# Attention scores and the gate's product with c from float32r parts, with the step orders of all engines written anew

## The chip, the cores and the metric

The kernel runs on the 8 cores of one Trainium2 chip. Each core takes 4 of the 32 graphs and all the weights, and the cores exchange nothing. The metric is the device time of the slowest core in microseconds (us). A core has five engines: TensorE (PE, with its weight loads listed apart as PEld), VectorE (DVE), ScalarE (ACT), GpSimd (POOL) and SyncE (SP), which here only issues transfers.

## The reference, cut to what matters

Each graph has 256 nodes with 256 features, and an adjacency matrix. A GAT layer with a residual comes first, then a layer of 8-head attention with a gate and a residual.

```python
h = relu(layernorm(x))                      # first layer: GAT
Wh = h @ W
e = leaky((Wh @ a1)[:, :, None] + (Wh @ a2)[:, None, :])
x = x + leaky(softmax(where(adj > 0, e, -9e15), axis=1) @ Wh)
h = relu(layernorm(x))                      # second layer: 8 heads of 32
q, k, v = h @ Wq.T, h @ Wk.T, h @ Wv.T
scores = where(adj != 0, q @ k.T / sqrt(32), -inf)    # per head
c = softmax(scores) @ v
gate = sigmoid(concat([c, h]) @ Wg.T + bg)
x = x + gate * h + (1 - gate) * c
```

## The kernel before

A core's four graphs (g = 0 to 3) pass through the same steps, interleaved. Rows of 256 nodes or features lie as two tiles of 128 partitions (T = FT = 2). There are eight PSUM banks of 512 float32 columns; `take(k, ...)` on PE (L136) waits until the bank's last content has been read by the engine that consumes it.

Each engine runs one list of step calls, written out by hand: PE L357 to L376, DVE L567 to L587, ACT L718 to L733, POOL L803 to L806, SP L845 to L849. An engine does its calls in that order, and semaphores alone tie the engines together. So a call that waits holds up everything behind it on its engine.

The GAT part of a graph: layer norm on DVE (`statistics`, `normalise`), `feature_transposes` (L165), `products` with W (L185), `sibling_rows` (L201), leaky and exponential on ACT, masked maxima on DVE (`gat_maxima`, L477), `graph_sum` (L210), `residual`.

The attention part: `feature_transposes2` (L219), then `qk_product` and `values` (L147 to L149) from float32r parts. A float32 number is split into a high part, which ACT's copy rounds to float32r, and a low part, the rest; `split_products` adds high x high, high x low and low x high. `qk_out` on ACT (L661) copies q and k from PSUM to `QT` and `KT` in float32.

`scores(o, g, four banks)` (L254) multiplies four heads for each of two row tiles: eight float32 products, each with 32 contraction rows and 256 columns, four of them side by side in four 32-row strips of the array. `score_max` on DVE (L500) takes the masked maxima of one head and so frees its bank; `max_parts`, `max_transposes` (L262) and `max_out` (L671) turn the maxima into rows. `scores_t` (L277, L280, L285) adds mask, minus maximum and the transposed scores in PSUM: sixteen small bf16 products, four float32r ones with `sel`, and eight float32 ones like those of `scores`. Then ACT's `exps` (L677), `tile_sum` on DVE or POOL (L518, L788), `weighted` (L297), `sums` (L310), `inverse_sum` on ACT, `attention_out` on DVE (L527), which writes c to `C`.

The gate: `gate_x` (L329, L147 to L149) uses float32r parts; `gate_c` (L344) multiplies c by the gate's other half of weights `wgc` in float32, 128 rows by 256 columns, four products per graph. `keep_warm` (L157) issues products that nothing reads.

Of the kernel before, what the change touches and what calls it, by code (L numbers as in the profile page):

```python
# [13 lines left out]
def gnn_kernel(nc: bass.Bass, x, adj, adjt, w0, a0, wq, wk, wv, wg, bg, out):  # L14
# [9 lines left out]
    BANKS = 8  # L24
    NEG = -1e30
# [13 lines left out]
    with ctx:  # L39
# [62 lines left out]
        w_hi, w_lo = sems("w_hi", 4), sems("w_lo", 4)  # L102
# [7 lines left out]
        q_mm, k_mm, v_mm, q_out, k_out, v_out = [sem(n) for n in ("q_mm", "k_mm", "v_mm", "q_out", "k_out", "v_out")]  # L110
# [7 lines left out]
        d_made, xc_made = sem("d_made"), sem("xc_made")  # L118
# [14 lines left out]
        def _(pe):  # L133
# [88 lines left out]
            def qk_product(n, g, k):  # L222
# [3 lines left out]
                ps = take(k, ("qk", n, g), (q_out, k_out)[n], g + 1)  # L226
# [38 lines left out]
            def scores_t(o, g, *ks):  # L265
# [12 lines left out]
                for r in range(HG):  # L278
                    d = slice(r * DK, (r + 1) * DK)
                    pe.matmul(ps[r][:, :], sel[d, o, :], NMT[g % 2][d, :].rearrange("p (a n) -> p a n", a=1).broadcast_to([DK, T, N]),  # L280
                              start=False, stop=False)
                for t in range(T):
                    for r in range(HG):
                        d = slice(r * DK, (r + 1) * DK)
                        last = pe.matmul(ps[r][:, t * N:(t + 1) * N], KT[g % 2][d, o, t * P:(t + 1) * P], QT[g % 2][d, o, :],  # L285
                                         start=False, stop=(t == T - 1))
# [50 lines left out]
            def gate_c(g, f=None, tile=None):  # L337

                for half in range(FT) if f is None else (f,):
                    pe.wait_ge(c_out, FT * g + half + 1)  # L340
                    if g == 0 and half == 0:
                        pe.wait_ge(w_in[4], 16)
                    for t in range(T) if tile is None else (tile,):
                        last = pe.matmul(ring["zt", g, t], C[g % 2][:, half, t * P:(t + 1) * P], wgc[:, half, :],  # L344
                                         start=False, stop=(half == FT - 1 and (t + 1) % ring["zn", g] == 0))
# [17 lines left out]
            qk_product(0, 0, 3); sibling_rows(3, 4); qk_product(1, 0, 6); feature_transposes2(1, 7); values(0, 0)
            scores(0, 0, 1, 2, 5, 3); scores(1, 0, 6, 4, 7, 0); qk_product(0, 1, 1); qk_product(1, 1, 2)
            graph_sum(2, 5); values(1, 1); max_transposes(0, 3); scores(0, 1, 6, 2, 4, 7); scores_t(0, 0, 0, 5, 1, 3)
            graph_sum(3, 6); feature_transposes2(2, 2); scores_t(1, 0, 0, 4, 5, 1); scores(1, 1, 3, 7, 6, 2)
            weighted(0, 0, 0); sums(0, 0); values(2, 4); feature_transposes2(3, 3); bias_rows(5); qk_product(0, 2, 7)
            max_transposes(1, 1); weighted(1, 0, 6); sums(1, 0); scores_t(0, 1, 4, 2, 0, 7); qk_product(1, 2, 1)
            scores_t(1, 1, 3, 4, 6, 2); scores(0, 2, 0, 1, 5, 7); qk_product(1, 3, 3); qk_product(0, 3, 4)
            scores(1, 2, 6, 0, 2, 1); scores(0, 3, 3, 5, 7, 4); gate_x(0, 6); gate_c(0); max_transposes(2, 0)  # L370
            scores(1, 3, 2, 1, 3, 5); weighted(0, 1, 0); sums(0, 1); scores_t(0, 2, 7, 6, 4, 2); weighted(1, 1, 1)
# [7 lines left out]
        def _(dve):  # L379
# [140 lines left out]
            def attention_out(o, g):  # L520
# [366 lines left out]
```

## Time and profile before

| | |
|---|---|
| median of 3 runs | 104.88 us (104.42 to 104.96) |
| the profiled execution | 105.59 us, its slowest core's span 103.8 us |
| spans of the 8 cores | 101.9 to 103.8 us |
| PE busy in the slowest core | 95.7 us (92%) |
| DVE, ACT, POOL busy | 75.8, 62.4, 27.4 us |

The median and the profiled execution are times of the whole program; a span runs from a core's first instruction to its last, and is shorter by 1.8 us in the profiled execution. Queries of the trace are of the slowest core, core 4, where nothing else is said.

### The profile page before, as it was taken

To read this page: it belongs to the slowest core of one execution; us is meant where nothing else is said; L and a number is where in the kernel's file an instruction comes from. 1 tells how busy PE (TensorE), PEld (TensorE's weight loads), DVE (VectorE), ACT (ScalarE), POOL (GpSimd) and SP (SyncE) were. 2 spreads that over 40 slices of the span, in tenths; PEclk is the share of its full clock that TensorE was granted. 3 is DMA by queue.
4 is the path that set the end of the run, shared out by engine and by line. 5 is a ranking of instruction groups with operands and counts; after the bars stand their busy time and mean duration, and the time that the engine had idled before them with its cause. 6 is when DMAs were issued, how large, how long until landed. Compare 5 with 4: busy or idle time off the path is not lost.

```text
span 103.8 us, 2745 instructions; the slowest of 8 cores (101.9 to 103.8 us)
## 1 busy us (share of the span) xinstructions
PE 95.7 (92%) x992; PEld 71.9 (69%) x992; DVE 75.8 (73%) x288; ACT 62.4 (60%) x143; POOL 27.4 (26%) x38
## 2 busy tenths in 40 slices
PE   1987998999999999999999999999999999999950
PEld 0335984868897997775976887884569557985930
DVE  1667609999999994969963959999640942779881
ACT  4020589979699545586836874003649759955930
POOL 5000060510000597075300029600000009093040
PEclk9996799999999999999999999999999999999999
DMA  1968999800001112122112000022000000003223
GB/s 47 257 141 219 365 257 246 282 8 0 6 0 28 51 51 56 43 55 53 36 51 56 1 0 0 25 54 53 26 6 0 0 6 0 0 0 111 101 85 124
DMA packets 8464, 7.53 MB, mean 73 GB/s; under 512 B 1281, under 2 KB 8449, under 8 KB 8450
## 3 DMA queue, kind: packets, MB, share of 16 engines
q1 hardware_dynamic: 8306, 7.22, 24.8%
q8 instruction: 8, 0.13, 0.6%
q10 hardware_dynamic: 144, 0.13, 0.4%
q14 instruction: 6, 0.05, 0.2%
HBM read 4.72 MB, written 1.05 MB: 56 GB/s over the span
## 4 chain that ended last, share of the span: by engine, by line
PE 81%; DMA 6%; DVE 5%; ACT 2%; issue 2%; SPq 1%; DVEq 0%
PE bank L147 8%; PE bank L254 8%; PE bank L297 7%; PE bank L149 7%; PE bank L148 7%; PE bank L285 7%; PE bank L344 6%; DMA w0s<-in_w 6%; PE bank L185 6%; PE bank L210 5%; PE bank L280 3%; PE bank L310 3%; PE bank L277 3%; PE bank L354 2%; PE bank L219 2%
## 5 line engine op out<-in xcount | busy, mean ns | idle before, releaser
L500 DVE CUSTOM_DVE_ANT_0 SM<-bank,MN 128x256 f32<-128x256 f32 x64 | 22.9, 417 | 1.4 <-PE bank L254 1.4
L677 ACT ACTIVATE PT<-bank 128x512 f32<-128x512 f32 x32 | 17.0, 600 | 4.5 <-PE bank L285 3.2
L788 POOL TENSOR_TENSOR PA<-PT 128x256 f32<-128x256 f32 x12 | 9.1, 777 | 37.4 <-ACT PT L677 37.3
L518 DVE TENSOR_TENSOR PA<-PT 128x256 f32<-128x256 f32 x20 | 8.8, 471 | 4.9 <-ACT PT L677 4.9
L185 PE MATMUL bank<-w0s,HT 128*128 128x258 f32 (+1 forms) x32 | 9.6, 431 | 1.6 <-DMA w0s<-in_w 1.2
L254 PE MATMUL bank<-KT,QT 32*128 32x256 f32 x128 | 8.8, 393 | 0.2 <-issue 0.2
L185 PEld LDWEIGHTS bank<-w0s,HT 128*128 128x128 f32 x32 | 6.4, 217 | 3.4 <-DMA w0s<-in_w 2.1
L297 PE MATMUL bank<-PT,V 128*32 128x256 f32 x128 | 8.5, 384 | 0.0
L285 PE MATMUL bank<-QT,KT 32*128 32x256 f32 x128 | 8.3, 374 | 0.0
L210 PE MATMUL bank<-WH,E 128*128 128x256 f32 x32 | 7.8, 386 | 0.1
L452 DVE BATCH_NORM_STATS2 bst<-X 128x6 f32<-128x256 f32 x16 | 6.0, 417 | 2.2 <-POOL X L784 1.3
L344 PE MATMUL bank<-wgc,C 128*128 128x256 f32 x32 | 7.6, 379 | 0.0
L157 PE MATMUL bank<-identb 128*128 128x512 bf16 x15 | 5.6, 487 | 2.1 <-POOL identb L744 2.1
L254 PEld LDWEIGHTS bank<-KT,QT 32*128 32x128 f32 x128 | 6.0, 184 | 1.6 <-issue 0.6
L210 PEld LDWEIGHTS bank<-WH,E 128*128 128x128 f32 x32 | 5.7, 189 | 1.9 <-issue 1.2
L771 POOL TENSOR_SCALAR MN<-ADJ 128x512 bf16<-128x512 int32 x2 | 3.9, 1930 | 11.9 <-DMA ADJ<-in_adj 11.8
L285 PEld LDWEIGHTS bank<-QT,KT 32*128 32x128 f32 x128 | 6.2, 184 | 0.6
L616 ACT ACTIVATE HT<-bank 128x512 f32<-128x512 f32 x2 | 1.2, 598 | 8.9 <-PE bank L165 8.9
L344 PEld LDWEIGHTS bank<-wgc,C 128*128 128x128 f32 x32 | 5.8, 190 | 0.6
L297 PEld LDWEIGHTS bank<-PT,V 128*32 128x32 f32 x128 | 3.5, 109 | 3.4 <-issue 1.7
L779 POOL TENSOR_TENSOR WH<-WH,ri 128x512 f32<-128x512 f32 x2 | 2.1, 1043 | 13.9 <-DVE ri L483 13.9
L477 DVE CUSTOM_DVE_ANT_0 E<-E,M 128x256 f32<-128x256 f32 x8 | 3.1, 421 | 3.5 <-ACT E L631 3.4
(125 smaller groups left out, 248.5 us busy)
## 6 DMA issues: line engine op xcount, KB each, us to landing
MR<-M SPq DMA_DIRECT2D x48, 32.0 KB, 1.8
X<-in_x SPq DMA_DIRECT2D x4, 256.0 KB, 5.0
ADJT<-in_adjt SPq DMA_DIRECT2D x4, 256.0 KB, 7.7
ADJ<-in_adj SPq DMA_DIRECT2D x4, 256.0 KB, 8.0
out_dram<-OUT SPq DMA_DIRECT2D x3, 256.0 KB, 2.6
w0s<-in_w SPq DMA_DIRECT2D x1, 256.0 KB, 6.4
raw<-in_wq SPq DMA_DIRECT2D x1, 256.0 KB, 7.8
raw<-in_wk SPq DMA_DIRECT2D x1, 256.0 KB, 7.4
```

The source lines that it names most:

```text
L147: pe.matmul(ps, lh, rh, start=start and n == 0, stop=False)
L148: pe.matmul(ps, lh, rl, start=False, stop=False)
L185: last = pe.matmul(ps[:, 0:n], HT[g % 2][:, f, t * P:(t + 1) * P], w0s[:, f, 0:n], start=(f == 0), stop=(f == FT - 1))
L210: last = pe.matmul(ps[:, t * F:(t + 1) * F], E0[g % 2][:, j, t * P:(t + 1) * P], WH[g % 2][:, j, 0:F], start=(j == 0), stop=(j == T - 1))
L254: last = pe.matmul(ps[r][:, t * N:(t + 1) * N], QT[g % 2][d, o, t * P:(t + 1) * P], KT[g % 2][d, o, :], start=True, stop=True)
L285: last = pe.matmul(ps[r][:, t * N:(t + 1) * N], KT[g % 2][d, o, t * P:(t + 1) * P], QT[g % 2][d, o, :], start=False, stop=(t == T - 1))
L297: last = pe.matmul(ps[r * DK:(r + 1) * DK, 0:N], V[g][:, t, o * P + r * DK:o * P + (r + 1) * DK], PT[HG * o + r][:, t, :], start=(t == 0), ...
L344: last = pe.matmul(ring["zt", g, t], C[g % 2][:, half, t * P:(t + 1) * P], wgc[:, half, :], start=False, stop=(half == FT - 1 and (t + 1) ...
L500: last = dve.tensor_tensor_reduce(out=SM[u][:, t, :], in0=ring["s", u, g][:, t * N:(t + 1) * N], in1=MN[g][:, t, :], scale=-1.0, scalar=BI ...
L518: dve.tensor_tensor(PA[u][:, :], PT[u][:, 0, :], PT[u][:, 1, :], ALU.add).then_inc(p_add[FT * g + u // HG], 1)
L677: act.activation(flat(PT[u][:, :, :]), ring["st", u, g][:, :], ACT.Exp, scale=SCALE).then_inc(p_exp, 1)
L788: pool.tensor_tensor(PA[u][:, :], PT[u][:, 0, :], PT[u][:, 1, :], ALU.add).then_inc(p_add[FT * g + u // HG], 1)
```

## The change

1. `scores` and the last part of `scores_t` take q and k as float32r parts: `QTh`, `KTh` (ACT's `qk_out`) and `QTl`, `KTl` (a new step `qk_low` on DVE, which reads the bank and the high part). The bank of q or k is now freed by `qk_low`, no longer by `qk_out`.
2. `gate_c` takes c as parts `CH` (new `c_high` on ACT) and `CL` (new `c_low` on POOL five times and DVE three times), and `wgc` as `wgch` and `wgcl` (`weights(4)`, once on ACT and once on POOL). Only the last half of the last graph stays float32.
3. `C` is now the GAT's buffer `HR`, and `G` the GAT's `E0`; `SM`, a scratch output that nothing reads, has two buffers where it had eight (`KEPT`). Waits keep these reuses apart.
4. The first `keep_warm` has eight products where it had ten, two more stand behind `vector_rows`, and the one at PE's end is gone.
5. All lists of calls are written anew. Twenty tile sums are on POOL and twelve on DVE, where there were twelve and twenty; POOL also has the residuals of graphs 2 and 3, more masks, and the low parts of `wk`, `wv` and `wgc`; ACT has two of the four `gat_weights_norm`.

```diff
             def scores(o, g, *ks):
...
-                    pe.wait_ge(q_out, g + 1)
-                    pe.wait_ge(k_out, g + 1)
+                    pe.wait_ge(q_low, g + 1)
+                    pe.wait_ge(k_low, g + 1)
...
-                for t in range(T):
-                    for r in range(HG):
-                        d = slice(r * DK, (r + 1) * DK)
-                        last = pe.matmul(ps[r][:, t * N:(t + 1) * N], QT[g % 2][d, o, t * P:(t + 1) * P], KT[g % 2][d, o, :],
-                                         start=True, stop=True)
+                Qh, Ql, Kh, Kl = QTh[g % 2], QTl[g % 2], KTh[g % 2], KTl[g % 2]
+                for t in range(T):
+                    for i, (q, c) in enumerate(((Qh, Kh), (Qh, Kl), (Ql, Kh))):
+                        for r in range(HG):
+                            d = slice(r * DK, (r + 1) * DK)
+                            last = pe.matmul(ps[r][:, t * N:(t + 1) * N], q[d, o, t * P:(t + 1) * P], c[d, o, :],
+                                             start=(i == 0), stop=(i == 2))
...
             def gate_c(g, f=None, tile=None):
 
+                parts = f != FT - 1
                 for half in range(FT) if f is None else (f,):
-                    pe.wait_ge(c_out, FT * g + half + 1)
+                    if parts:
+                        pe.wait_ge(c_lo[g], half + 1 if f is not None else FT)
...
+                        if parts:
+                            last = split_products(ring["zt", g, t], [(CH[g % 2][:, half, q], CL[g % 2][:, half, q], wgch[:, half, :], wgcl[:, half, :])],
+                                                  start=False, stop=done)
...
+            def qk_low(n, g):
+                dve.wait_ge((q_out, k_out)[n], g + 1)
+                hi, lo = ((QTh, QTl), (KTh, KTl))[n]
+                dve.tensor_tensor(flat(lo[g % 2][:, :, :]), ring["qk", n, g][:, :], flat(hi[g % 2][:, :, :]).bitcast(f32),
+                                  ALU.subtract).then_inc((q_low, k_low)[n], 1)
...
+            def c_high(o, g):
+                act.wait_ge(c_out, FT * g + o + 1)
...
+                act.activation(CH[g % 2][:, o, :], C[g % 2][:, o, :], ACT.Copy).then_inc(c_hi, 1)
...
-            keep_warm(10, 0); feature_transposes(0, 0); vector_rows(1); products(0, 0, 2); feature_transposes(1, 3)
+            keep_warm(8, 0); feature_transposes(0, 0); vector_rows(1); keep_warm(2, 2); products(0, 0, 2)
```

PE before, from the last product of `values(0)` through `scores` of graph 0 to the first `qk_product` of graph 1 (a row stands for equal instructions in a line, xN their number; `wvh` is a weight's high part, `H2l` a low part of the normalised features):

```order
L149 MATMUL bank<-wvh,H2l 128x256
L254 MATMUL bank<-KT,QT 128x256 x16
L147 MATMUL bank<-H2h,wqh 128x256
L148 MATMUL bank<-H2l,wqh 128x256
L149 MATMUL bank<-H2h,wql 128x256
```

The same place now, with the first two of the four groups of twelve products:

```order
L155 MATMUL bank<-wvh,H2l 128x256
L262 MATMUL bank<-KTh,QTh 128x256 x4
L262 MATMUL bank<-KTl,QTh 128x256 x4
L262 MATMUL bank<-KTh,QTl 128x256 x4
L262 MATMUL bank<-KTh,QTh 128x256 x4
L262 MATMUL bank<-KTl,QTh 128x256 x4
L262 MATMUL bank<-KTh,QTl 128x256 x4
```

Sixteen float32 products became forty-eight float32r ones, in groups of four heads.

DVE before, from the last maximum of graph 0's heads to the first of graph 1's (the numbers in names are buffers; `NM` holds maxima, `NMW` their parts, `bst` and `mv` the layer norm's statistics):

```order
L500 ISA SM_7,NM_0<-bank0,MN_0 128x256
L500 ISA NM_0 128x1
L483 RECIPROCAL ri0<-rs0 128x2
L512 CAST NMW_0<-NM_0 128x8x2
L514 TENSOR_TENSOR NMW_0<-NM_0,NMW_0 128x8x2
L452 BN_STATS bst<-X_2 128x6 x2
L456 BN_AGGR mv<-bst 128x2 x2
L500 ISA SM_0,NM_1<-bank6,MN_1 128x256
```

The same place now:

```order
L530 ISA SM_1,NM_0<-bank4,MN_0 128x256
L530 ISA NM_0 128x1
L519 TENSOR_TENSOR QTl_1<-bank3,QTh_1 128x512
L542 CAST NMW_0<-NM_0 128x8x2
L544 TENSOR_TENSOR NMW_0<-NM_0,NMW_0 128x8x2
L519 TENSOR_TENSOR KTl_1<-bank1,KTh_1 128x512
L474 BN_STATS bst<-X_2 128x6 x2
L478 BN_AGGR mv<-bst 128x2 x2
L530 ISA SM_0,NM_1<-bank6,MN_1 128x256
```

The low parts of graph 1's q and k stand on either side of the parts of the maxima. PE's `scores(0, 1)` waits for both low parts.

PE at the end, now (before, `wgc,C 128x256 x4` stood behind the transposes, and then one idle product):

```order
L373 MATMUL bank<-ident,HR 128x128 x4
L153 MATMUL bank<-wgch,CH 128x256
L154 MATMUL bank<-wgcl,CH 128x256
L155 MATMUL bank<-wgch,CL 128x256
L153 MATMUL bank<-wgch,CH 128x256
L154 MATMUL bank<-wgcl,CH 128x256
L155 MATMUL bank<-wgch,CL 128x256
L364 MATMUL bank<-wgc,HR 128x256 x2
```

The first half of graph 3's gate product is in parts, the last half still float32.

## Rows read from the trace of the kernel before

**Rows 1.** Spans of cores and the TensorE clock that was granted, 1.000 being full.
```profile
core 0: 103.0 us, clock 1.000
core 4: 103.8 us, clock 0.984
```

**Rows 2.** The page: busy time of each engine, and share of the span.
```profile
PE 95.7 (92%) x992; PEld 71.9 (69%) x992; DVE 75.8 (73%) x288; ACT 62.4 (60%) x143; POOL 27.4 (26%) x38
```

**Rows 3.** Windows: stretch, length, busy us of each engine (instructions), clock, DMA.
```profile
8.50:31.90 23.40, 22.68 (x128) 18.40 (x128) 19.38 (x65) 18.11 (x50) 3.71 (x3) 0.93 0.51 148
31.90:64.90 33.00, 32.73 (x414) 25.85 (x414) 26.45 (x120) 21.44 (x48) 13.34 (x15) 1.00 0.15 38
64.90:98.14 33.24, 33.14 (x430) 24.40 (x431) 23.37 (x83) 19.60 (x41) 7.78 (x9) 1.00 0.10 30
...
33.00:52.30 19.30, 19.17 (x226) 15.35 (x219) 16.78 (x85) 12.27 (x29) 10.06 (x12) 1.00 0.19 50
```

**Rows 4.** The chain that ended last: start, us, what.
```profile
31.88 1.94 PE bank L254 x32
...
48.12 1.00 PE bank L297 x16
49.12 0.43 PE bank L310 x8
...
51.58 0.22 PE bank L317 x2
...
53.21 0.22 PE bank L262 x2
...
59.80 0.86 PE bank L254 x16
...
79.51 1.73 PE bank L344 x8
...
98.14 1.31 PE bank L344 x6
```

**Rows 5.** Timeline of PE: start, us to the last end, instructions.
```profile
55.16 0.51 PE L280 MATMUL bank<-NMT,sel 32*128 32x512 f32 x4
55.49 1.03 PE L285 MATMUL bank<-QT,KT 32*128 32x256 f32 x16
...
56.69 0.28 PE L148 MATMUL bank<-H2l,wkh 128*128 128x256 f32 x1
56.80 0.28 PE L149 MATMUL bank<-H2h,wkl 128*128 128x256 f32 x1
```

**Rows 6.** Timeline of ACT, then of PE, at graph 0's maxima.
```profile
40.68 0.38 ACT L671 ACTIVATE NMT<-bank 128x256 fp32r<-128x256 f32 x1
...
41.42 0.39 PE L277 MATMUL bank<-M,identb 32*32 32x512 bf16 x1
```

**Rows 7.** Timeline of DVE: first head's maxima, idle stretches, relu's low part and its successor.
```profile
33.02 0.42 DVE L500 CUSTOM_DVE_ANT_0 SM<-bank,MN 128x256 f32<-128x256 f32 x1 [0.22 <-PE bank L254]
...
40.77 0.75 DVE L452 BATCH_NORM_STATS2 bst<-X 128x6 f32<-128x256 f32 x2 [1.33 <-POOL X L784]
...
46.14 0.69 DVE L491 SCALAR_TENSOR_TENSOR H2l<-bank,H2h 128x512 fp32r<-128x512 f32 x1 [0.96 <-ACT H2h L655]
46.74 0.75 DVE L487 TENSOR_TENSOR X<-X,HR 128x512 f32<-128x512 f32 x1
```

**Rows 8.** The first graph sum in cores 0 and 4: duration ns, first and last start.
```profile
L210 PE MATMUL bank<-WH,E x32: 377/379/483, 17.1 to 43.3; 128*128 128x256 f32 x32
...
L210 PE MATMUL bank<-WH,E x32: 377/379/483, 18.4 to 44.7; 128*128 128x256 f32 x32
```

**Rows 9.** Groups by line: a mask and the sums of PT's tiles.
```profile
L418 DVE TENSOR_SCALAR MN<-ADJ 128x512 bf16<-128x512 int32 x2 | 0.8, 420 | 0.0
L518 DVE TENSOR_TENSOR PA<-PT 128x256 f32<-128x256 f32 x20 | 8.8, 471 | 4.9 <-ACT PT L677 4.9
L788 POOL TENSOR_TENSOR PA<-PT 128x256 f32<-128x256 f32 x12 | 9.1, 777 | 37.4 <-ACT PT L677 37.3
```

More of the change, by code:

```diff
@@ L24, in gnn_kernel @@
     BANKS = 8
+    KEPT = 2
     NEG = -1e30
@@ L281, in scores_t @@
                               start=False, stop=False)
+                Qh, Ql, Kh, Kl = QTh[g % 2], QTl[g % 2], KTh[g % 2], KTl[g % 2]
                 for t in range(T):
[L283 to L286, printed above, removed]
+                    for i, (c, q) in enumerate(((Kh, Qh), (Kh, Ql), (Kl, Qh))):
+                        for r in range(HG):
+                            d = slice(r * DK, (r + 1) * DK)
+                            last = pe.matmul(ps[r][:, t * N:(t + 1) * N], c[d, o, t * P:(t + 1) * P], q[d, o, :],
+                                             start=False, stop=(t == T - 1 and i == 2))
                 last.then_inc(st_mm, 1)
@@ L363, in _ @@
[L363 to L371, printed above, removed]
-            sums(1, 1); scores_t(1, 2, 3, 5, 7, 6); max_transposes(3, 0); gate_x(1, 1); c_transposes(0, 0); gate_c(1)
@@ L373, in _ @@
-            scores_t(0, 3, 4, 2, 3, 5); weighted(0, 2, 7); sums(0, 2); weighted(1, 2, 6); sums(1, 2)
-            scores_t(1, 3, 1, 0, 4, 2); c_transposes(1, 7); gate_x(2, 3); values(3, 5); gate_c(2); c_transposes(2, 1)
-            weighted(0, 3, 6); sums(0, 3); sums(1, 3, 0); weighted(1, 3, 4); gate_x(3, 2, 5); c_transposes(3, 7)
-            gate_c(3, 0); gate_c(3, 1); keep_warm(1, 3)
+            keep_warm(8, 0); feature_transposes(0, 0); vector_rows(1); keep_warm(2, 2); products(0, 0, 2)
+            feature_transposes(1, 3); products(1, 0, 4); first_columns(); products(0, 1, 5); sibling_rows(0, 6)
@@ new lines, in _ @@
+            feature_transposes(2, 7); products(1, 1, 0); keep_warm(1, 1); feature_transposes(3, 1); sibling_rows(1, 3)
+            products(0, 2, 2); keep_warm(1, 4); graph_sum(0, 4); products(1, 2, 6); graph_sum(1, 5); products(0, 3, 0)
+            bias_rows(7); feature_transposes2(0, 3); products(1, 3, 4); keep_warm(1, 1); sibling_rows(2, 1)
+            keep_warm(1, 2); sibling_rows(3, 2); qk_product(1, 0, 5); qk_product(0, 0, 6); feature_transposes2(1, 0)
+            values(0, 4); scores(0, 0, 3, 1, 7, 2); scores(1, 0, 5, 6, 0, 4); qk_product(0, 1, 3); qk_product(1, 1, 1)
@@ new lines, in _ @@
+            graph_sum(2, 7); graph_sum(3, 2); max_transposes(0, 5); scores(0, 1, 6, 0, 4, 7)
+            scores_t(0, 0, 3, 1, 2, 5); values(1, 6); feature_transposes2(2, 0); scores_t(1, 0, 3, 1, 2, 4)
+            scores(1, 1, 5, 7, 6, 0); qk_product(1, 2, 3); weighted(0, 0, 1); sums(0, 0); weighted(1, 0, 2)
+            sums(1, 0); feature_transposes2(3, 4); qk_product(0, 2, 5); max_transposes(1, 7); values(2, 6)
+            scores_t(0, 1, 0, 3, 1, 5); scores(0, 2, 7, 4, 2, 6); qk_product(1, 3, 0); scores_t(1, 1, 3, 7, 1, 5)
@@ new lines, in _ @@
+            qk_product(0, 3, 4); scores(1, 2, 2, 6, 3, 0); weighted(0, 1, 7); sums(0, 1); scores(0, 3, 4, 1, 5, 2)
+            gate_x(0, 6); max_transposes(2, 3); gate_c(0); scores_t(0, 2, 0, 4, 3, 1); scores(1, 3, 5, 7, 6, 2)
+            weighted(1, 1, 0); sums(1, 1); scores_t(1, 2, 4, 5, 3, 1); c_transposes(0, 7); values(3, 6)
+            max_transposes(3, 2); weighted(0, 2, 4); sums(0, 2); scores_t(0, 3, 5, 3, 7, 2)
+            scores_t(1, 3, 0, 6, 1, 4); weighted(1, 2, 5); sums(1, 2); weighted(0, 3, 3); sums(0, 3); gate_x(1, 7)
@@ L378, in _ @@
+            c_transposes(1, 2); gate_c(1); gate_x(2, 0); gate_c(2); c_transposes(2, 6); sums(1, 3, 1)
+            weighted(1, 3, 5); gate_x(3, 4, 7); c_transposes(3, 2); gate_c(3, 0); gate_c(3, 1)
         @block.vector
```

148 lines of the change are left out of this document (89 added, 59 removed).

## The prediction

> **What bounds the kernel now.** I read the spans of the cores first. Seven cores are at clock 1.00 or just under it, and core 4, the slowest, had its TensorE clock halved for a while near the start [rows 1, 3]. Then the busy shares: PE 92%, DVE 73%, ACT 60%, POOL 26% [rows 2]. A share alone says little, so the windows come next: from 31.9 to 98.1 us PE is busy 65.9 of 66.2 us, and DVE 49.8 [rows 3]. The reader is to see a PE that never waits for two thirds of the kernel. The chain of waits agrees: its pieces there are PE's own products, one behind the other [rows 4]. So what PE is spared between 31.9 and 98.1 us is gained, as long as the others keep up. In the first half of that stretch DVE is the one to watch: it is busy 26.5 of 33.0 us and its idle stretches are short [rows 3, 7]. Ahead of 31.9 us the kernel is a chain through DMA, PE, ACT and DVE, and after 98.1 us it is ACT, DVE and the stores.
>
> **The change part by part.**
>
> *Scores.* Eight float32 products of four heads side by side take 0.86 us [rows 4] (59.80; sixteen records, two for each product; those of `scores_t` have the same form [rows 5]). That is four rounds of 0.216 us, each of 2 x 256 columns. In parts there are twenty-four products, six rounds of 256 columns. No row shows a round of that kind. Two rows bound it. A full-array float32r product of 256 columns follows the next one in 0.11 to 0.12 us (56.69 to 56.80) [rows 5]. And four float32r products of 512 columns in the same 32-row strips need 0.33 us from their start to the next round's (55.16 to 55.49) [rows 5], in which 512 columns at 2.4 GHz take 0.21; so four weight loads of 128 columns side by side take at most 0.12 us. I take 0.117 us, as both rows come to it. The low end is 0.107 (256 columns at 2.4 GHz), the high end 0.216 (a round as it is now). Six rounds of 0.117 are 0.70 us, 0.16 less than 0.86. There are 8 calls of `scores` and 8 of `scores_t`: 16 x 0.16 = 2.6 us (by the low end 3.5 us gained, by the high end 16 x 0.43 = 6.9 us lost).
>
> The row on issue speaks for the middle: graph 0's maxima are out of ACT at 40.68 + 0.38 = 41.06 us, and the sixteen small products that wait for them have all started by 41.42 us [rows 6], 0.36 / 16 = 0.022 us each. Twenty-four need 0.54 us at that rate, less than 0.70. If the issue took more than 0.86 / 24 = 0.036 us each, the call would be slower than now; that is part of rival D. The Trainium skill, "TensorE: Matmul & The Clock Gate", section "Wait — 56ns, not 53.3ns?", gives about 62 ns that the sequencer spends on each MATMUL when hardware decode is off; by it a call would need 24 x 0.062 = 1.49 us and 16 calls would lose 10 us. The trace disagrees by its 0.022 us.
>
> *Gate.* Four float32 products take 1.73 us [rows 4] (at 79.51), 0.43 each; three float32r ones take 0.35 [rows 5]. Fourteen of the sixteen are changed: 14 x 0.08 = 1.1 us. This has direct rows at both ends, so its bounds are narrow (0.9 to 1.3).
>
> *Bias transposes and idle products.* `bias_rows`, 0.22 us at 51.58 [rows 4], moves ahead of `feature_transposes2(0)`, where PE waits for the layer norm: 0.2 us gained. Idle products at the start stand where PE waits for `w0`; the one removed at the end is behind everything. Nothing.
>
> *What DVE gets.* `qk_low` reads a 512-column bank as relu's low part does, one each 0.60 us [rows 7] (46.14 to 46.74); eight are 4.8 us. Eight tile sums leave, 8 x 0.47 = 3.8 us at the mean [rows 9]; three `c_low` come. In sum 1 to 2 us more on 75.8. What counts is the stretch from the first head's maxima (33.0) to `max_transposes(1)` on PE (53.21). DVE is busy for 16.8 us of it [rows 3] (last row). It gets two `qk_low` (1.3), two masks (0.8) and three tile sums (1.4), and loses one residual (0.7): 19.6 us, done at 52.6 if it never waits. PE will ask for it at 54.2: 53.21, and one more `qk_product` ahead of it (twelve products, 1.4), and `weighted` with `sums` (1.4; 48.12 and 49.12 in [rows 4]) in place of `values` (1.4), less the bias (0.2), less four faster calls (0.6), and 0.4 of a wait below. The cover is 1.6 us; each us of waits of DVE beyond it is lost. Before it waited 1.33 and 0.96 us there [rows 7].
>
> *Waits that appear.* (a) From 31.88 + 1.94 = 33.82 on, the next `qk_product` needs a bank that the first head's maxima free, and these run from 33.02, close behind the previous DVE work [rows 4, 7]. DVE has two `qk_low` and the bias before that now, less a key mask and two weights' low parts, and I put it at the same time. So the 0.3 us that PE gains on the first two calls of `scores` are waited away. Queued behind: the products of q and k and all of PE's list. (b) `scores(0, 1)` needs the low part of k, which DVE makes after the parts of the maxima; PE has only the 0.22 us of `max_transposes` in between, so 0.6 - 0.2 = 0.4 us. Bounds 0 and 0.8. (c) `gate_c(0)` waits for POOL: sums at 0.78 us [rows 9], a longer mask, `weights(4)` and `c_low(1, 0)` stand in one queue. I put it 0.2 us late; 0 to 1.5. (d) Small ones at banks that are freed by other engines, 0.3 us. Together 1.2 us.
>
> *POOL, ACT.* POOL gets eight more tile sums at 0.78 us [rows 9], more masks and residuals, some 14 us on 27.4; ACT some 5 us on 62.4 [rows 2]. Both stay under 70%, and the late gate chain has nearly the same tail after PE's last product as before. The reuse of buffers waits for things long past: c of graph 0 for graph 2's residual, the gate for graph sums. The two scratch buffers make DVE wait for its own work of two steps ago: nothing. The loads are the same, with `w0` still fourth; the third and fourth x are ahead of the masks. The layer norm of graph 3 leaves the chain at 20 us; but the copies of weights and the bias step come into it, so the attention starts at the same time by my count, give or take 0.7 us.
>
> *Sum.* 2.6 + 1.1 + 0.2 - 1.2 = 2.7 us. The profiled execution took 105.59 us, span 103.8: with this 102.9. The median, 104.88, is 0.7 us below it; core 0's span is 0.8 us below core 4's [rows 1], so I take the median as executions without the slow clock. So 104.88 - 2.7 = 102.2 us.
>
> **Rivals.**
>
> *B: DVE becomes the bound in the first half.* For it: the cover is only 1.6 us, and DVE waited 2.3 us in the same stretch before [rows 7]. Against it: these two waits were for POOL's residual and relu's high part, and in the new lists other work stands ahead of both. Should they come back, with one of `qk_low` waiting a further 0.2 us for ACT's high part, DVE is 0.9 us late, and as much again for graphs 2 and 3. 102.2 + 1.8 = 104.0 us.
>
> *C: rounds of 0.15 us.* The weight loads come every round, four at once, where before there was one round of loads in 0.216 us. At (0.86 + (1.3 - 1.2) / 16) / 6 = 0.145 us a round the whole gain is gone (1.3 being gate and bias, 1.2 the waits). The rows for and against are those of the bounds. Time about 104.9. The Trainium skill, "TensorE: Matmul & The Clock Gate", section "Measured speedup vs the span model", has 3.07 x for four row strips at once; by it a round would take 4 / 3.07 x 0.117 = 0.152 us. The four strips of the float32 rounds here run at 0.216 us, the time of one full product's two passes (1.73 / 8) [rows 4], which is no loss at all.
>
> *D, the slower side: a round in strips cannot go below 0.216 us* because the loads of the next weights bound it. Then scores lose 6.9 us, the gate still gives 1.1 and the bias 0.2, and the new waits mostly vanish: 104.88 + 6.9 - 1.3 = 110.5 us. It decides from 0.145 us a round.
>
> *E: the clock at the start.* Core 4 was at 1.2 GHz for a while after 8.5 us (mean clock 0.93 to 31.9) [rows 3] and started the first graph sum at 18.4 us, core 0 at 17.1 [rows 8]. PE pauses ahead of its first product with `w0`; two idle products now stand in the pause, and two fewer ahead of it. If one core meets a slow clock in most executions, the median rises by up to 1.3 us: 103.5.
>
> That the change is not what it says can be left out: the order of PE shows the new products.
>
> **How the numbers follow.** The forecast case (101.2 to 103.2) has 0.60, B 0.18, E 0.08, C 0.06, D 0.08 with other ways to be slower. What a measurement of this kernel can tell from no change is 0.5%, 0.52 us: faster means below 104.36, slower above 105.40. The forecast, E and most of B are faster: 0.60 + 0.08 + 0.15 = 0.83. The rest of B and C: 0.09 within. D: 0.08 slower. The range goes from 101.0 (rounds at 0.107 us or fewer waits) to 104.6 (B with more).
>
> **What would show it.** The lines for `scores` in the chain: 0.70 us for a call where there were 0.86. Line 364 and the gate's products: 1.4 us for four in place of 1.73. PE's busy time 3 to 4 us lower, its idle time in 32 to 95 us about 1 us higher, with DVE (k's low part) and POOL (c's low part) as releasers. B would show as PE waiting for `NMW` or a bank of DVE's around 54 and 66 us. D would show as pitches of 0.2 us in the strips. Wrong it would be if PE's last gate product starts later than 96 us.

## The result: slower, by a late clock in two or three cores

| | median us | range | ratio to before, 95% interval |
|---|---|---|---|
| before | 104.70 | 104.42 to 104.96 | |
| after | 107.39 | 107.28 to 107.75 | 1.0265 [1.0231, 1.0299] |

The forecast was 102.2 us, 101.0 to 104.6, with 0.08 on slower. It was wrong. In some executions one die runs at a lower clock and takes longer; the ratios leave these out. What the median hides, the spans of the cores show. This is the list of cores after the change, span and mean granted clock:

```profile
core 0: 105.5 us, clock 0.989
core 1: 106.0 us, clock 1.000
core 2: 101.1 us, clock 1.000
core 3: 104.3 us, clock 0.997
core 4: 101.6 us, clock 0.995
core 5: 101.1 us, clock 0.988
core 6: 101.5 us, clock 0.995
core 7: 100.8 us, clock 0.988
```

Before, the spans were 101.9 to 103.8 us. Five cores are now at 100.8 to 101.6, faster than any before; three are at 104.3 to 106.0, and the slowest core is the metric. In the other three timed executions two or three cores were late as well (103.8 to 105.7 us), and not always the same ones. So two questions are to be kept apart: what makes a core late, and what the change is worth in a core that isn't.

**The late cores.** The timelines of PE in core 1 (late), and below the "..." in core 2, from the first idle product on: start, us to the last end, line, tiles, count. L171 is the transposes, L178 is `vector_rows`: two products with one contraction row, which the expectations below call the bias rows (`bias_rows` is another step).

```profile
2.14 3.60 PE L163 MATMUL bank<-identb 128*128 128x512 bf16 x8 [2.14 <-POOL identb L792]
5.92 1.11 PE L171 MATMUL bank<-ident,XN 128*128 128x128 f32 x4 [0.18 <-DVE XN L488]
6.96 2.07 PE L178 MATMUL bank<-a0r,oner 1*128 1x512 f32 x2
8.97 1.03 PE L163 MATMUL bank<-identb 128*128 128x512 bf16 x2
9.79 1.91 PE L191 MATMUL bank<-w0s,HT 128*128 128x256 f32 x4
...
2.15 3.60 PE L163 MATMUL bank<-identb 128*128 128x512 bf16 x8 [2.15 <-POOL identb L792]
6.01 0.66 PE L171 MATMUL bank<-ident,XN 128*128 128x128 f32 x4 [0.27 <-DVE XN L488]
6.60 1.12 PE L178 MATMUL bank<-a0r,oner 1*128 1x512 f32 x2
7.65 0.60 PE L163 MATMUL bank<-identb 128*128 128x512 bf16 x2
8.09 1.03 PE L191 MATMUL bank<-w0s,HT 128*128 128x256 f32 x4
```

Read the durations of equal rows against each other. The eight idle products take 3.60 us in both cores, 0.43 each for 512 columns, which is 1.2 GHz. Then core 2 is at 2.4 GHz: transposes 0.66, `vector_rows` 1.12, the four products 1.03. Core 1 needs 1.11, 2.07 and 1.91 for the same work; it is still at 1.2 GHz. It gets to 2.4 GHz only at 14.4 us (core 0 at 14.5, core 3 at 11.5; the others, and all cores before, at 5 to 8). Its first scores start at 35.3 us, core 2's at 29.8. The clock column above doesn't show this: core 1 reads 1.000.

**The other cores.** In core 2 from the first scores to the last gate product, first before, then after (stretch, length, busy us of PE, PEld, DVE, ACT, POOL):

```profile
29.60:97.30 67.70, 67.34 (x852) 51.55 (x852) 51.23 (x204) 41.77 (x91) 22.22 (x24) 1.00 0.12 33
```

```profile
29.80:96.20 66.40, 64.79 (x992) 52.47 (x991) 55.04 (x204) 45.33 (x100) 31.00 (x33) 1.00 0.12 32
```

PE is busy 2.6 us less (the prediction had 3 to 4), and idle 1.6 us where it was idle 0.4; DVE has 3.8 us more and POOL 8.8. From the first scores to the last gate product (median of the eight cores) the body shrank from 67.66 to 66.21 us, 1.4 and not 2.7.

The chain of waits in core 2 has the calls of `scores_t` and `scores`, and the timeline of PE the gate's four tiles with c and the next group:

```profile
55.48 0.71 PE bank L295 x17
56.19 0.71 PE bank L262 x20
```

```profile
89.26 0.28 PE L153 MATMUL bank<-wgch,CH 128*128 128x256 f32 x1
...
90.71 0.60 PE L373 MATMUL bank<-ident,HR 128*128 128x128 f32 x4
```

0.71 us a call for 0.86 [rows 4], and 90.71 - 89.26 = 1.45 us for the gate's four products for 1.73 [rows 4]. Both steps of the sum are there, but for the first two calls: together they take 2.0 us (median of the cores) for 2.14, where 0.3 were to go.

What took part of it back stands in DVE's timeline, at the parts of the maxima of graphs 0 and 2 (line 542 casts 16 columns, line 544 subtracts as many), and below the "..." POOL's at the same times:

```profile
37.54 1.21 DVE L542 CAST NMW<-NM 128x16 fp32r<-128x16 f32 x1
38.79 0.18 DVE L544 TENSOR_TENSOR NMW<-NM,NMW 128x16 f32<-128x16 f32 x1
65.91 0.76 DVE L542 CAST NMW<-NM 128x16 fp32r<-128x16 f32 x1
66.70 0.65 DVE L544 TENSOR_TENSOR NMW<-NM,NMW 128x16 f32<-128x16 f32 x1
...
37.46 1.26 POOL L835 TENSOR_TENSOR X<-X,HR 128x512 f32<-128x512 f32 x1 [10.99 <-ACT HR L690]
65.90 0.73 POOL L843 TENSOR_TENSOR CL<-HR,CH 128x256 fp32r<-128x256 f32 x1
66.59 1.41 POOL L839 TENSOR_TENSOR PA<-PT 128x256 f32<-128x256 f32 x2
```

Before, these casts took 0.16 to 0.18 us in every core and graph. Now the first starts 0.08 us behind a residual of POOL and ends at 38.75, just behind the residual's end at 38.72; the pair at 66 us does the same with two operations of POOL. The table of PE's waits has the bill (total us, times, longest):

```profile
PE bank L270 <- DVE NMW L544: 1.1, 2, 0.6
```

So there were two theories to test. **Clock:** the changed start keeps TensorE slow in some cores. **Port:** certain operations of DVE stand still while POOL works on SBUF. The rivals: the late cores come from the new order of loads or products; the cast is slow by its own form, or DVE has simply too much to do.

### The profile page after: what moved, and what is told of

Read it like the earlier page. It is cut to its first block, busy times and chain, and to the rows that moved or that the text cites. A ratio compares the mean times of both kernels' runs of the same rounds, so it can differ in the third digit from the quotient of the medians.

```text
span 106.0 us, 3083 instructions; the slowest of 8 cores (100.8 to 106.0 us)
## 1 busy us (share of the span) xinstructions
PE 95.5 (90%) x1133; PEld 74.1 (70%) x1133; DVE 81.7 (77%) x289; ACT 66.7 (63%) x154; POOL 40.9 (39%) x52
## 4 chain that ended last, share of the span: by engine, by line
PE 64%; DVE 19%; issue 5%; ACT 5%; DMA 3%; DVEq 0%; ACTq 0%
PE bank L191 7%; PE bank L153 7%; PE bank L307 6%; PE bank L155 6%; PE bank L154 6%; DVE SM L530 6%; PE bank L295 5%; PE bank L288 3%; PE bank L262 3%; DMA X<-in_x 3%; PE bank L320 3%; PE bank L285 3%; DVE XN L492 2%; PE bank L171 2%; PE bank L178 2%
## 5 line engine op out<-in xcount | busy, mean ns | idle before, releaser
L839 POOL TENSOR_TENSOR PA<-PT 128x256 f32<-128x256 f32 x20 | 15.2, 777 | 19.9 <-ACT PT L716 19.8
L835 POOL TENSOR_TENSOR X<-X,HR 128x512 f32<-128x512 f32 x2 | 2.5, 1270 | 12.6 <-ACT HR L690 12.6
L548 DVE TENSOR_TENSOR PA<-PT 128x256 f32<-128x256 f32 x12 | 4.9, 414 | 2.5 <-ACT PT L716 2.5
L826 POOL TENSOR_SCALAR M<-ADJT 128x512 bf16<-128x512 int32 x3 | 6.3, 2096 | 0.3
L492 DVE TENSOR_SCALAR XN<-X,mv,rstd 128x256 f32<-128x256 f32 x8 | 5.5, 723 | 0.6 <-ACT rstd L649 0.6
L262 PE MATMUL bank<-KTh,QTh 32*128 32x256 f32 x64 | 5.4, 318 | 0.3 <-DVE KTl L519 0.2
L655 ACT ACTIVATE HT<-bank 128x512 f32<-128x512 f32 x3 | 1.8, 594 | 5.7 <-PE bank L171 5.7
L163 PEld LDWEIGHTS bank<-identb 128*128 128x128 bf16 x14 | 1.6, 124 | 5.4 <-issue 3.2
L530 DVE DVE_READ_ACCUMULATOR2_ANT NM<- 128x1 f32 x64 | 5.2, 81 | 0.0
L559 DVE TENSOR_TENSOR HR<-bank,RI 128x256 f32<-128x256 f32 x8 | 3.3, 417 | 2.4 <-ACT RI L728 2.4
```

Source lines behind the costliest of these rows:

```text
L163: pe.matmul(banks[k][:, :], identb[:, :], identb[:, :].rearrange("p (a c) -> p a c", a=1).broadcast_to([P, 4, P]), start=True, stop=True)
L262: last = pe.matmul(ps[r][:, t * N:(t + 1) * N], q[d, o, t * P:(t + 1) * P], c[d, o, :], start=(i == 0), stop=(i == 2))
L492: last = dve.tensor_scalar(XN2[g][:, t, :], X[g][:, t, :], mv[:, 1, g, t, 0:1], rstd[:, 1, g, t:t + 1], ALU.subtract, ALU.mult)
L530: last = dve.tensor_tensor_reduce(out=SM[u % KEPT][:, t, :], in0=ring["s", u, g][:, t * N:(t + 1) * N], in1=MN[g][:, t, :], scale=-1.0, sc ...
L839: pool.tensor_tensor(PA[u][:, :], PT[u][:, 0, :], PT[u][:, 1, :], ALU.add).then_inc(p_add[FT * g + u // HG], 1)
```

## The experiments

All times are of the slowest core; ratios are to the kernel before, timed on the same chip. A difference between two experiments is that of their ratios times 104.7.

| | what | median us | ratio, 95% |
|---|---|---|---|
| s1 | after, start as before | 104.11 | 0.9936 [0.9913, 0.9959] |
| s2 | after, ten idle products, two behind the bias rows | 104.45 | 0.9979 [0.9960, 0.9997] |
| s3 | before, start as after | 107.63 | 1.0269 [1.0237, 1.0302] |
| c1 | after, the two ahead of the bias rows | 104.19 | 0.9951 [0.9926, 0.9977] |
| c9 | after, nine idle products | 106.89 | none; single times 104.26, 106.31, 107.48, 107.79 |
| n8 | after, eight and none behind | 108.26 | 1.0356 [1.0339, 1.0372] |
| s4 | s1, scores in float32 | 105.68 | 1.0085 [1.0055, 1.0116] |
| g1 | s1, gate in float32 | 105.18 | 1.0030 [1.0008, 1.0052] |
| e5 | s1, POOL's low part of `wv` later | 103.88 | 0.9922 [0.9891, 0.9953] |
| e6 | e5, POOL's residual behind the cast | 103.61 | 0.9887 [0.9854, 0.9919] |
| e7 | e5, that residual on DVE | 103.00 | 0.9821 [0.9783, 0.9859] |
| e8 | e7, POOL waits for graphs 2 and 3 too | 102.24 | 0.9758 [0.9732, 0.9784] |
| e9 | e8 with c1's start | 102.37 | 0.9768 [0.9730, 0.9806] |
| f4 | e8, scores in float32 | 103.73 | 0.9911 [0.9879, 0.9943] |
| p1 | before, one more addition on POOL | 106.32 | 1.0158 [1.0136, 1.0180] |

### The start: s1, s2, s3, c1, c9, n8

```diff
 # s1 (s3 is the reverse, in the kernel before)
-keep_warm(8, 0); feature_transposes(0, 0); vector_rows(1); keep_warm(2, 2); products(0, 0, 2)
+keep_warm(10, 0); feature_transposes(0, 0); vector_rows(1); products(0, 0, 2)
 # s2
+keep_warm(10, 0); feature_transposes(0, 0); vector_rows(1); keep_warm(2, 2); products(0, 0, 2)
 # c1
+keep_warm(8, 0); feature_transposes(0, 0); keep_warm(2, 2); vector_rows(1); products(0, 0, 2)
 # c9
+keep_warm(9, 0); feature_transposes(0, 0); vector_rows(1); keep_warm(2, 2); products(0, 0, 2)
 # n8
+keep_warm(8, 0); feature_transposes(0, 0); vector_rows(1); products(0, 0, 2)
```

> The changed kernel with the start of the one before: ten idle products ahead of the first transposes and none behind the bias rows. Clock theory (in two or three cores of eight TensorE reaches its fast clock only at 11 to 14 us, because the idle products were split): all cores rise by 8 us as before, no core starts its first scores later than 31.5 us, and the slowest core ends at 102 to 103.5 us, 4 to 5.5 us under the changed kernel's 107.4. Rival (the late clock comes from something else, such as the new order of loads or of the first products): still some cores at 11 to 14 us, time 106.5 to 108.

> The changed kernel with ten idle products ahead of the first transposes and the two behind the bias rows kept. If the number ahead of the transposes decides, as s1: 102 to 103.5 us. If the two behind are what hurts (they make a pause ahead of the first products look different, or delay them), 106 to 108 us.

> The kernel before with only the start of the changed one: eight idle products ahead of the first transposes, two behind the bias rows; nothing else changed. Clock theory: the late clock comes over to the old kernel, its slowest core ends 3 to 4.5 us later, 107.5 to 109.5 us. Rival (the start is innocent): 104.7 us, as before, within 0.5.

s1 gives 104.11 us (I had 102 to 103.5) and all cores reach 2.4 GHz by 8 us. s2, with the two products behind kept, has the same: 104.45 us, all cores by 8 us. So the two behind are not what hurts; by the ratios they cost 0.45 us. s3 puts one line of the new start into the old kernel and gives 107.63 us, ratio 1.0269, where the whole change gave 1.0265: two of its cores rise at 11.6 and 14.4 us. That settles the main question. The start alone costs 2.8 us in the old kernel and 3.4 in the new one (1.0265 - 0.9936); the loads and the order of the other products are innocent of the late cores.

> The changed kernel with the two idle products ahead of the bias rows in place of behind them (eight ahead of the first transposes, as in it). If the one-row products directly behind the transposes are what keeps TensorE at 1.2 GHz, this cures it: 102.5 to 104.5 us. If the eight ahead of the transposes are too few by themselves: 106.5 to 108 us, with two or three cores that reach the fast clock at 11 to 15 us.

> The changed kernel with nine idle products ahead of the first transposes. If the cores differ only in when the clock is looked at against the end of the idle products, nine lie between eight (107.4) and ten (104.4): one core in eight late now and then, 104.5 to 107. If it is a sharp edge, either of the two.

> The changed kernel with eight idle products ahead of the first transposes and none behind them or the bias rows. If the one-row products behind the transposes are what TensorE's clock stays low on, and the two idle products behind them come too late to matter: as the changed kernel, 107 to 108 us, with some cores that reach the fast clock at 11 to 15 us. If the two products cause the delay by themselves: 102.5 to 104.5.

c1 has eight idle products ahead of the transposes like the slow kernel, and is as fast as s1; all its cores rise by 8.2 us. n8 without the two behind is worse than with them: one core rises at 11.4 and three at 18 us. Nine idle products gave four times too far apart for a ratio, and c9 decides nothing. The timeline of PE in n8, core 3, and then in c1, core 1:

```profile
5.53 1.06 PE L171 MATMUL bank<-ident,XN 128*128 128x128 f32 x4
6.52 2.07 PE L178 MATMUL bank<-a0r,oner 1*128 1x512 f32 x2
8.52 2.08 PE L191 MATMUL bank<-w0s,HT 128*128 128x256 f32 x4
...
14.51 2.07 PE L191 MATMUL bank<-w0s,HT 128*128 128x258 f32 x4
...
17.65 1.20 PE L191 MATMUL bank<-w0s,HT 128*128 128x258 f32 x4
```

```profile
5.53 0.81 PE L171 MATMUL bank<-ident,XN 128*128 128x128 f32 x4
6.17 0.59 PE L163 MATMUL bank<-identb 128*128 128x512 bf16 x2
6.70 1.12 PE L178 MATMUL bank<-a0r,oner 1*128 1x512 f32 x2
```

In both kernels the transposes start at 5.53 us behind eight idle products. What follows them differs: in n8 one-row products (1*128 in the row: one row of the array), 2.07 us of them at 1.2 GHz, in c1 full ones first, and the one-row products behind them already run at 2.4 GHz (1.12). In n8 PE goes on from one product to the next, full ones from 8.52 us on, and the clock stays at 1.2 GHz till 18 us. So the full products did not bring it for 9 us either. The same number of idle products, put behind the one-row products (the changed kernel) or ahead of them (c1), makes 3.3 us. That the order does it is shown; that it is the single row isn't, as no run puts full products of the same length in the place of the one-row ones. The Trainium skill, "TensorE: Matmul & The Clock Gate", section "What's actually happening", says that the slow clock is the default and that activity of the array releases it. The trace agrees with the first half: the first idle products run at 1.2 GHz in every core of the changed kernel, 0.43 us from one to the next. As to the second, core 3 of n8 stays at 1.2 GHz through 15.8 us of products without a pause. Why the same kernel has early and late cores in one execution, no run shows.

### The worth of the parts: s4, g1, f4

```diff
 # s4 (in s1) and f4 (in e8): scores; scores_t likewise
-for i, (q, c) in enumerate(((Qh, Kh), (Qh, Kl), (Ql, Kh))):
+for i, (q, c) in enumerate(((Qh, Kh),)):          # QTh, KTh in float32
 # g1
-parts = f != FT - 1
+parts = False
```

> s1 with the score products in float32 again (one product where there are three in parts; the low parts of q and k are still made and waited for). If the parts save what the calls show (16 calls, 0.86 against 0.70 us), and nothing else takes it back: 2.0 to 2.6 us slower than s1, 104.5 to 105.5 us. If DVE bounds half of the attention, only the calls of the second half count: 0.8 to 1.6 us slower than s1.

> s1 with all products of the gate with c in float32 again (the parts of c are still made, nobody waits for them). If the fourteen products in parts save 0.08 us each and nothing takes it back: 1.0 to 1.2 us slower than s1. If the waits for the low part of c take it back: 0.3 to 0.7 us slower. If the gate's products lie in the shadow of another engine: the same as s1.

> e8 with the score products in float32 again, as s4 is to s1. There the parts were worth 1.6 us of the 2.6 that the calls add up to. If the rest was held back by DVE (which waited for POOL): here they are worth 2.0 to 2.6 us, 104.3 to 104.9. If the parts are worth less by their own waits, for the low parts of q and k above all: 1.5 us again, 103.7.

The parts of the gate are worth 1.0 us (1.0030 - 0.9936), those of the scores 1.6 in s1 (1.0085 - 0.9936) and 1.6 in e8 (0.9911 - 0.9758). I had put 2.0 to 2.6 for s4 unless DVE bounds a part, and again for f4, on the theory that DVE's stalls had swallowed the rest; that fell. Where the rest goes is read from the median starts in the eight cores (us from one step to the next; mt is `max_transposes`):

| | first scores | to mt(0) | to mt(1) | to mt(2) | to mt(3) | to the last gate product | body |
|---|---|---|---|---|---|---|---|
| before | 30.30 | 8.18 | 13.05 | 16.41 | 7.58 | 22.45 | 67.66 |
| after | 31.00 | 9.07 | 13.91 | 14.48 | 9.03 | 19.71 | 66.21 |
| s1 | 31.12 | 9.08 | 13.91 | 14.47 | 9.05 | 19.72 | 66.24 |
| g1 | 31.23 | 9.07 | 13.91 | 14.48 | 9.35 | 20.43 | 67.26 |
| e5 | 30.00 | 9.20 | 13.90 | 14.49 | 9.04 | 19.72 | 66.34 |
| e6 | 30.44 | 8.48 | 14.76 | 14.49 | 9.04 | 19.72 | 66.49 |
| e7 | 30.14 | 8.48 | 13.99 | 14.50 | 9.04 | 19.72 | 65.75 |
| e8 | 30.09 | 8.48 | 14.00 | 13.81 | 8.99 | 19.72 | 64.98 |
| f4 | 30.55 | 8.56 | 14.12 | 14.49 | 9.34 | 19.96 | 66.46 |
| p1 | 30.36 | 9.41 | 13.22 | 16.42 | 7.58 | 22.47 | 69.09 |

(The lists differ between before and after, so their columns compare only up to mt(0) and in the sum.) From e8 to f4 the two stretches up to mt(1) grow by 0.08 and 0.12 us, though six calls lie in them, 6 x 0.16 = 0.96. The other three grow by 0.68, 0.35 and 0.24 with ten calls in them, 1.27 of 1.6. So before mt(1) 0.76 us of the faster calls is waited away, though the cast takes 0.17 us in e8. DVE is the bound there: in core 2 of e8 it is busy 22.46 of the 22.60 us from 30.0 to 52.6.

### The port: e5, e6, e7, e8, e9, p1

```diff
 # e5 (in s1), POOL's weights(n)
+if n == 2:
+    pool.wait_ge(x1_made[1], 1)
 # e6 (in e5), POOL's residual(g); on DVE statistics(1, 2) behind score_max(0, 1)
+if g == 2:
+    pool.wait_ge(m_lo, 1)
 # e7 (in e5): residual(2) off POOL's list, and on DVE's
-max_parts(0); qk_low(1, 1); statistics(1, 2)
+max_parts(0); qk_low(1, 1); residual(2); statistics(1, 2)
 # e8 (in e7), POOL
-tile_sum(5, 1); c_low(1, 0); tile_sum(7, 1); tile_sum(4, 1); tile_sum(1, 2); tile_sum(0, 2); c_low(0, 1)
+c_low(1, 0); pool.wait_ge(m_lo, 3); tile_sum(5, 1); tile_sum(7, 1)
+tile_sum(4, 1); tile_sum(1, 2); tile_sum(0, 2); pool.wait_ge(m_lo, 4); c_low(0, 1)
 # p1 (in the kernel before), POOL, ahead of residual(2)
+pool.wait_ge(zz, 1)
+pool.tensor_tensor(OUT[1][:, :, :], OUT[1][:, :, :], OUT[1][:, :, :], ALU.add)
 # p1, first on POOL's list: a content for OUT
+pool.memset(OUT[1][:, :, :], 1.0).then_inc(zz, 1)
```

> The kernel before with one operation added on POOL, an addition of 128x512 float32 in SBUF (1.28 us) directly ahead of its residual of graph 2, so that it runs while DVE comes to its cast of graph 0's maxima (128x16, 0.18 us before). It adds no result. Port theory: the cast ends when the addition ends and so takes 0.9 to 1.2 us in every core, and the maxima's transposes come that much later; the residual is late too; the time goes up by 0 to 0.8 us, since DVE had some room here. Rival (the cast of the changed kernel is slow by its own form or its place): 0.18 us as before.

This run tells the rivals of the port theory apart, since the old kernel's cast was never slow. DVE's timeline in p1, core 2, and POOL's below the "...":

```profile
36.87 0.88 DVE L513 CAST NMW<-NM 128x16 fp32r<-128x16 f32 x1
37.78 1.20 DVE L515 TENSOR_TENSOR NMW<-NM,NMW 128x16 f32<-128x16 f32 x1
...
36.68 1.04 POOL L750 TENSOR_TENSOR OUT<-OUT 128x512 f32<-128x512 f32 x1
37.68 1.27 POOL L789 TENSOR_TENSOR X<-X,HR 128x512 f32<-128x512 f32 x1
```

The cast goes from 0.18 to 0.88 us in all eight cores (0.879 to 0.883; I had 0.9 to 1.2) and ends 0.03 us behind POOL's addition. The subtraction behind it then meets the residual, which POOL had started in time, and takes 1.20 for 0.18. The cast's form is the same as before, so it is POOL's work beside it. The time rose by 1.65 us, more than the 0 to 0.8 I had written. The median mt(0) is 1.2 us later behind the first scores, and that isn't made up for. POOL's residual is later too; how much of the 1.65 us that is, the run doesn't tell apart.

The Trainium skill, "SBUF — State Buffer", section "Who interferes with whom", says that DVE and GpSimd share one pair of SBUF ports. Two kinds of DVE operation want it: a cast or the like that uses both of DVE's ports, and one with two SBUF inputs beside a GpSimd operation that reads SBUF. In the first case whoever issues first has the pair for the whole instruction, and the other one is blocked. The trace agrees in its ends: 37.75 against 37.72 here, 38.75 against 38.72 in the changed kernel. But it doesn't hold for every pair. In core 2 of the changed kernel DVE adds two tiles of SBUF inside a mask that POOL makes from `ADJ`, also in SBUF, and takes its usual 0.41 us:

```profile
43.91 0.41 DVE L548 TENSOR_TENSOR PA<-PT 128x256 f32<-128x256 f32 x1
...
42.54 1.92 POOL L822 TENSOR_SCALAR MN<-ADJ 128x512 bf16<-128x512 int32 x1
```

> s1 with one wait added on POOL: the low part of the values' weights waits until DVE has made the residual of graph 1. In s1 six cores of eight start their first scores at 30.9 to 31.6 us and two at 29.7; in core 0 that residual takes 1.75 us where it runs into POOL's low part (started 0.15 us ahead of it), in core 2, where DVE came first, 0.68. Theory (a DVE operation with two operands in SBUF waits while a POOL operation holds their ports): all cores start their first scores at 29.5 to 30.3 us, and the kernel ends 0.8 to 1.2 us earlier than s1, at 102.9 to 103.3. Rival (the two groups of cores come from the arrival of loads or from the clock): the two groups stay, time as s1, 104.1.

In s1, DVE's residual of graph 1 in core 0 and, below the "...", in core 2; then POOL's low part of `wv` in core 0 and core 2:

```profile
22.56 1.75 DVE L509 TENSOR_TENSOR X<-X,HR 128x512 f32<-128x512 f32 x1
...
22.43 0.68 DVE L509 TENSOR_TENSOR X<-X,HR 128x512 f32<-128x512 f32 x1
...
22.41 1.35 POOL L813 TENSOR_TENSOR wvl<-raw,wvh 128x512 fp32r<-128x512 f32 x1 [0.25 <-ACT wvh L642]
...
22.51 1.73 POOL L813 TENSOR_TENSOR wvl<-raw,wvh 128x512 fp32r<-128x512 f32 x1 [0.47 <-ACT wvh L642]
```

Whoever starts first is the faster one: POOL in core 0 (1.35 us, and DVE 1.75 for 0.68), DVE in core 2 (0.68, and POOL 1.73). Alone, in e5, POOL's takes 1.27. In six cores of s1 DVE lost this race by 1.07 us; they started their scores at 30.9 to 31.6 us, the other two at 29.7 and 29.8. With e5's wait all eight residuals take 0.68 us and the median first scores come at 30.00 for 31.12. The time fell by only 0.15 us, within its interval; my 0.8 to 1.2 was wrong. The latest core still starts its scores at 30.84 (31.60 in s1). And the median stretch from the last gate product to the end was 5.1 us for 4.7, POOL's last output starting 0.3 us later; e6 and e7 with the same wait have 4.6 and 4.5 again, and what moved it isn't settled.

> e5, and on POOL the residual of graph 2 waits for DVE's parts of graph 0's maxima; on DVE the statistics of graph 2 move one score maximum back. In s1 the cast of these parts (128x16) took 1.22 us beside that residual, and 0.18 in the kernel before. Port theory: the cast takes 0.18 us, PE's transposes of the maxima of graph 0 start 1.0 us earlier relative to the first scores (9.1 us behind them in s1, 8.1 then), and since DVE bounds the first half the end comes 0.5 to 1.0 us earlier than e5. Rival (the cast is slow by its own strided form, or the waits come back behind it): cast 1.2 us or end within 0.2 us of e5.

The cast is at 0.17 us and mt(0) comes 0.7 us earlier, as the port theory wants, and the rival is right too: the gain is gone by mt(1) (14.76 for 13.90). In core 2 PE now waits 0.8 us for graph 2's layer norm (DVE's `XN`), where in e5 it doesn't; the residual that it needs is later, and so is `statistics(1, 2)`, which e6 moved as well. The time is 0.4 us under e5's, within the intervals, and the body is no shorter. Here making the other engine wait only moved the stall, as its result was wanted too.

> The wait at the start of e5, and the residual of graph 2 on DVE, behind the low part of graph 1's k, in place of POOL (e6's wait is not in it). By the port theory the cast beside it takes 0.18 us for 1.21, DVE makes the residual in 0.68, and DVE is 0.4 us earlier all through the first half; PE's transposes of graph 1's maxima start 22.7 us behind the first scores (e5: 23.1). Time 0.3 to 0.5 us under e5's 103.9. Rival (in e6 the gain of the cast was gone by graph 1's maxima, so something else bounds there): within 0.1 us of e5.

> e7, and POOL's work that falls beside the parts of graph 2's and graph 3's maxima waits for them (the tile sums of head 5 of graph 1 and behind it, the low part of c for head group 0 of graph 1). In the changed kernel these parts took 0.75 and 0.65 us, and 0.51, for 0.18; PE waited 1.1 us for them ahead of its transposes of graph 2's maxima. Port theory: all go to 0.18, the transposes come 1.0 us earlier, and another 0.6 to 1.0 us are gained on e7: 102.6 to 103.0. Rival (DVE is ahead of its next work there, or the POOL work that now waits is late): within 0.2 us of e7.

> e8 with the start of c1: eight idle products, transposes, two idle products, bias rows. If both starts only bring the clock up in time they are worth the same: within 0.3 us of e8. As the transposes start 0.6 us earlier than behind ten idle products but the first products 0.4 us later, I put it at 0.2 us slower.

e7 gives DVE the residual itself, 0.68 us of more work against 1.0 of standing still, and keeps the gain: body 65.75, 1.06 us under e5 in time (more than the 0.3 to 0.5 expected; the body alone fell by 0.6, and e5's longer end went). e8 has POOL wait at the later graphs, where its results were wanted later. DVE's parts of graph 2's maxima in e8, core 2, and POOL's work below:

```profile
66.29 0.18 DVE L542 CAST NMW<-NM 128x16 fp32r<-128x16 f32 x1
66.50 0.18 DVE L544 TENSOR_TENSOR NMW<-NM,NMW 128x16 f32<-128x16 f32 x1
...
65.58 0.74 POOL L845 TENSOR_TENSOR CL<-HR,CH 128x256 fp32r<-128x256 f32 x1
66.75 1.44 POOL L841 TENSOR_TENSOR PA<-PT 128x256 f32<-128x256 f32 x2 [0.44 <-DVE NMW L544]
```

POOL now waits 0.44 us (last bracket) and PE no longer has a wait for line 544. From mt(1) to mt(2) it takes 13.81 us for 14.50, and the kernel 102.24 us, the fastest version: 2.4% under the kernel before. Its body is shorter by 67.66 - 64.98 = 2.7 us, the forecast's gain; but its lists of DVE and POOL are not those that the forecast was made for, so landing on the forecast's number is in part luck. It bears out the prices of the products and not the count for DVE. Nor is e8 free of the port: DVE's tile sum at 47.73 in core 2 takes 0.93 us for 0.39 in the changed kernel, again beside one of POOL's. e9 shows that c1's start serves as well.

## Why the prediction was wrong, step by step

- **"Idle products at the start ... Nothing."** This is the step that failed, and it alone turned the sign: 2.8 us by s3, 3.4 by s1. I had asked what the idle products cost while PE waits for `w0`, and not what they are for. And the wait was read from core 4 alone (1.23 us): in the other seven cores of the kernel before, PE had no wait ahead of its first product with `w0`.
- **Rival E** named the place (two idle products fewer ahead, a pause, then the first products) and had 0.08 and "up to 1.3 us". Its size came from the one dip that core 4 showed, from full speed down and back [rows 3, 8]. What came was cores that don't get to full speed at all until 11.5 to 14.5 us, and started their scores at 33.7 to 35.3 us, the other five at 29.7 to 31.0. A case in which every product of the start runs at the slower level belonged into the range.
- **Scores, 16 x 0.16.** Right: 0.71 us a call for 0.70 predicted; rounds of 0.118 us. Rivals C and D fell, and so did the two estimates that the prediction drew from the Trainium skill, "TensorE: Matmul & The Clock Gate": 1.49 us a call by the 62 ns (hardware decode off) of the section "Wait — 56ns, not 53.3ns?", and 0.152 us a round by the 3.07 x of the section "Measured speedup vs the span model". The measured 0.71 and 0.118 decide.
- **Waits (a) and (b), 0.7 us.** Right in size, in part by luck: 0.76 us of the calls' gain is lost ahead of mt(1) (e8 against f4). In the changed kernel (a) alone shows as 0.2 and (b) as 0.2 (PE in core 2 waits for `KTl`); the rest goes because DVE is the bound up to there. Of (c) nothing showed.
- **Gate, 1.1 us.** Right: 1.0 by g1. The 0.2 of `bias_rows` was not tested.
- **"The cover is 1.6 us", DVE done at 52.6.** Wrong. I added up durations of DVE from the old trace, in which no POOL operation ran beside the short ones. In the new order the cast alone takes 1.21 for 0.18, and of four halves of `normalise` two take 0.8 for 0.4. The stretch that I had counted at 19.6 us of work took 21.2 in core 2 (row below), with DVE busy for 20.7. mt(1) came 21.2 us behind the first scores before and 23.0 after, where I had counted 22.2. That is rival B in its place and about its size (0.9 us there, again at graph 2), but not by its mechanism: DVE didn't wait for POOL's results but for its port.

```profile
31.05:52.23 21.18, 20.33 (x289) 16.48 (x290) 20.72 (x92) 13.83 (x32) 10.42 (x9) 1.00 0.13 33
```

- **"The attention starts at the same time ... give or take 0.7."** 31.1 us in s1 for 30.3, just outside; the port again, as e5 brings it to 30.0.
- **Its own test,** the last gate product later than 96 us: core 2 starts it at 96.2, the late cores at 99.9 to 101.5.

Of the 5.3 us between e8 and the changed kernel (by their ratios), the start makes 3.4, and the moves of e5 to e8, which take DVE and POOL apart, 1.9. Without the start's cost (s1, 104.1) the kernel would have been in the range, but still 1.9 us above the forecast.

## What to carry to other kernels

Idle products are there to bring the clock up; a step that takes some away, or changes what follows them, is priced at the whole start running at half speed in one core of eight, since the slowest core is the metric (here 2.8 to 3.4 us). Ask it of all cores' traces, not of one's. And when work moves to POOL, look at what DVE will run beside it: a cast of 16 columns took as long as POOL's addition beside it (1.21 and 1.26 us). Give such work to DVE itself if its result is wanted soon, and let POOL wait if not.

## What the runs showed of the hardware that was not expected

- A busy PE stayed at 1.2 GHz. With two one-row products behind eight idle ones and the transposes, two to four of the eight cores stayed there until 11 to 18 us (after, s3, n8); with two full products between the transposes and them none did (c1, all by 8.2 us).
- The mean granted clock of a core can read 1.000 in the list of cores while its first 14 us ran at 1.2 GHz (core 1 after). The durations of equal products tell it: 1.91 us for 1.03.
- One kernel in one execution has early and late cores, and which ones changes between executions.
- The interference of DVE and POOL is a race: 0.1 us decides which of the two loses, 1.1 us for DVE or 0.5 for POOL (s1). Not every pair takes part: DVE's sum of two SBUF tiles took 0.41 us inside a mask of POOL that reads SBUF.
